# Top-16 cross attention: where VectorE normalises the other half of the tokens

### What does this kernel compute?

```python
def _ln(x):
    m = x.mean(-1, keepdims=True)
    v = jnp.mean((x - m) ** 2, axis=-1, keepdims=True)
    return (x - m) * jax.lax.rsqrt(v + EPS)

x = x + g_msa * self_attn(_ln(x) * (1 + sc_msa) + sh_msa)        # window attention
h = _ln(x) * (1 + sc_mca) + sh_mca
q = (h @ w_q + b_q).reshape(B, L, H, D)                          # k, v: from the context, 77 rows
scores = jnp.einsum('bqhd,bkhd->bhqk', q, k) / 4
top_s, top_i = jax.lax.top_k(scores, 16)
attn = jax.nn.softmax(top_s, axis=-1)
x = x + g_mca * (einsum('bhqk,bhqkd->bqhd', attn, v[top_i]) @ w_co + b_co)
x = x + g_mlp * (swiglu(_ln(x) * (1 + sc_mlp) + sh_mlp))
```

### What was edited?

Two `norm` stages have a top-16 call directly behind them: that of the tokens b = 1 ahead of the first call and that of b = 0 (for the gated MLP) ahead of the second. In both, VectorE still takes mean and variance at the old place, but it writes `xn` behind the first of the four starting units of selection instead of ahead of it. The streams of the other engines, GpSimd's among them, keep their order.

```diff
--- before.py
+++ after.py
@@ -301,6 +301,8 @@
 
         relaxed = [s for s, following in zip(sched, sched[1:]) if s[0] == "norm" and following[0] == "attn" and following[1] != "t2"]
 
+        late = [s for s, following in zip(sched, sched[1:]) if s[0] == "norm" and following[0] == "attn" and following[1] == "t2"]
+
         def xn_sem(i, b):
 
             return "xn_pool" if ("norm", i, b) in relaxed else "xn_dve"
@@ -1280,13 +1282,20 @@
                 for t in range(TB):
                     ins_ = dve.bn_aggr(mv[:, t, :], stats[:, t, :])
                 ins_.then_inc(sem("mv"), mark("mv", i, b))
-                if ("norm", i, b) not in relaxed:
-                    if prev >= 0:
-                        filled(dve, (*ln_calls[prev], CC - 1))
-                    dve.wait_ge(sem("rstd"), at("rstd", i, b))
-                    for t in range(TB):
-                        dve.tensor_scalar(xn[:, t, :], x[:, b * TB + t, :], mv[:, t, 0:1], rstd[:, t:t + 1],
-                                          ALU.subtract, ALU.mult).then_inc(sem(xn_sem(i, b)), mark(xn_sem(i, b), i, b, t))
+                if ("norm", i, b) in late:
+                    norms_ahead.append((i, b))
+                elif ("norm", i, b) not in relaxed:
+                    normalized_tokens(i, b)
+
+            def normalized_tokens(i, b):
+
+                prev = ln_calls.index(("ln", i, b)) - 1
+                if prev >= 0:
+                    filled(dve, (*ln_calls[prev], CC - 1))
+                dve.wait_ge(sem("rstd"), at("rstd", i, b))
+                for t in range(TB):
+                    dve.tensor_scalar(xn[:, t, :], x[:, b * TB + t, :], mv[:, t, 0:1], rstd[:, t:t + 1],
+                                      ALU.subtract, ALU.mult).then_inc(sem(xn_sem(i, b)), mark(xn_sem(i, b), i, b, t))
 
             def turn(i, b):
 
@@ -1398,7 +1407,12 @@
                     linked(dve.reciprocal(rec[:, 0:16], tq[:, :, D]))
                     linked(dve.tensor_tensor(tq[:, :, 0:D], tq[:, :, 0:D], rec[:, 0:16].unsqueeze(2).to_broadcast([P, 16, D]), ALU.mult))
 
-                side(start)
+                if kind == "top" and norms_ahead:
+                    side(start[:1])
+                    normalized_tokens(*norms_ahead.pop())
+                    side(start[1:])
+                else:
+                    side(start)
                 if norms_ahead:
                     ln(*norms_ahead.pop())
                 steps = steps_of(kind)
```

### Where does the old version spend its time?

One profiled execution on the slowest core, in us unless ns is written; L12 is line 12 of the kernel. 1 busy time (PEld: TensorE's weight loads), 2 busy tenths in 40 slices (PEclk: granted clock), 3 DMA queues, 4 the chain that ended last, 5 costly groups with the idle time before them and its releaser, 6 DMA issues. The chain is left out here.

```text
span 1846.4 us, 25586 instructions
## 1 busy us (share of the span) xinstructions
PE 1340.2 (73%) x9181; PEld 705.9 (38%) x9181; DVE 1250.7 (68%) x3124; ACT 679.2 (37%) x820; POOL 526.3 (29%) x388
## 2 busy tenths in 40 slices
PE   2586857778677786779875664545547998999996
PEld 2432611112211123325554443323324556655565
DVE  8567399883888857665547567996996874434443
ACT  0243126666066672245413241322332211334431
POOL 6344035001030013332307453763762700000000
PEclk9765869999689996759986866557558999899998
DMA  5422601000500003411043613003003200000000
GB/s 175 118 61 52 140 9 58 7 5 24 99 4 7 7 7 84 95 24 30 1 101 80 141 22 72 1 13 68 1 10 123 69 0 13 1 1 12 12 12 12
DMA packets 57855, 81.73 MB, mean 44 GB/s; under 512 B 18557, under 2 KB 29058, under 8 KB 57474
## 3 DMA queue, kind: packets, MB, share of 16 engines
q1 hardware_dynamic: 43906, 55.09, 12.1%
q10 hardware_dynamic: 10272, 13.47, 4.3%
q0 software_dynamic: 3552, 11.54, 2.1%
HBM read 52.05 MB, written 17.25 MB: 38 GB/s over the span
## 5 line engine op out<-in xcount | busy, mean ns | idle before, releaser
L1045 ACT ACTIVATE area<-psum 128x1024 f32<-128x1024 f32 (+1 forms) x352 | 346.2, 1028 | 367.5 <-PE psum L711 308.4
L1328 DVE TENSOR_REDUCE mhalves<-psum 128x2 f16<-128x1024 f32 x256 | 306.8, 1224 | 36.9 <-PE psum L657 31.1
L738 PE MATMUL psum<-area,vs 128*32 128x512 f32 (+1 forms) x1408 | 231.6, 738 | 10.1 <-ACT area L1045 5.5
L711 PE MATMUL psum<-qs,ks 49*128 49x512 f16 (+1 forms) x640 | 138.7, 445 | 67.3 <-DVE mhalves L1328 25.0
L1664 POOL TENSOR_SCALAR vare<-mv 128x8 f32<-128x8 f32 x16 | 3.9, 246 | 579.7 <-DVE mv L1281 579.7
L657 PE MATMUL psum<-ks,qs 49*128 49x512 f16 x512 | 108.1, 422 | 73.5 <-ACT area L1045 49.0
L518 PE MATMUL psum<-ht,wm 128*128 128x512 f16 x576 | 129.6, 386 | 14.3 <-ACT area L1069 8.4
L699 PE MATMUL psum<-identf,vs 128*77 128x128 f32 x256 | 63.7, 429 | 97.6 <-POOL vs L1728 97.6
L711 PEld LDWEIGHTS psum<-qs,ks 49*128 49x128 f16 (+1 forms) x640 | 31.9, 104 | 260.5 <-issue 113.0
L1700 POOL MEMSET qs<- 1x4096 uint32 x10 | 35.0, 3502 | 327.9 <-PE psum L711 310.5
L1330 DVE TENSOR_REDUCE m<-psum 128x8 f16<-128x616 f32 (+1 forms) x96 | 88.3, 936 | 49.8 <-PE psum L665 48.8
(11 more groups left out here) (209 smaller groups left out, 2443.6 us busy)
## 6 DMA issues: line engine op xcount, KB each, us to landing
scratch<-area SPq DMA_DIRECT2D x28, 512.0 KB, 5.7
ht<-onorm SPq DMA_DIRECT2D x288, 32.0 KB, 2.0
qs<-scratch SPq DMA_DIRECT2D x60, 128.0 KB, 4.3
qs<-scratch ACTq DMA_DIRECT2D x60, 128.0 KB, 4.3
ks<-scratch SPq DMA_DIRECT2D x24, 128.0 KB, 4.1
ks<-scratch ACTq DMA_DIRECT2D x24, 128.0 KB, 7.3
stage<-in_L_xcond_w_m_dram POOLq DMA_DIRECT2D x12, 256.0 KB, 3.1
stage<-in_L_xcond_e_w_dram POOLq DMA_DIRECT2D x12, 256.0 KB, 3.1
```

What stands on the lines that cost most here:

```text
L711: mm = pe.matmul(sl[k][0:nk, j * 512:(j + 1) * 512], ks[lo:lo + HALF, 2 * p + j, at_:at_ + nk], qs[lo:lo + HALF, p, qh * 512:(qh + 1) * 51 ...
L738: mm = pe.matmul(o[32 * c:32 * c + 32, :], vs[0:nk, vt, 2 * p + j, :], e[qh][0:nk, j, :], start=(kt == 0), stop=(kind != "self" or kt == T ...
L1045: act.activation(pr[0:nk, n % RP, :], src[0:nk, :], ACT.Exp, scale=SCALE).then_inc(free(("s", a, b, i)), 1)
L1328: dve.tensor_reduce(mhalves[:, p % 2, n, :, t:t + 1], src, AX.X, ALU.max, negate=True).then_inc(free(("p1", a, b, p, u)), 1)
```

### What were the times without the change?

| | |
|---|---|
| measured runs | 1848.65, 1852.78, 1846.01 us |
| the profiled execution | 1848.23 us, its span 1846.4 us |
| granted TensorE clock, mean | 0.815 |
| busy share of the span | TensorE 73%, VectorE 68%, ScalarE 37%, GpSimd 29% |
| the two top-16 calls lie at | about 1138 to 1250 us and 1281 to 1395 us |
| inside the first (1144 to 1241 us, 97.0 us) | VectorE busy 95.04 us, GpSimd 68.05, TensorE 46.49, ScalarE 33.17 |

### What was expected?

VectorE was taken to bound the top-16 calls; no gain from rstd and about 3.4 us lost per call through GpSimd's delay gave 6.8 us (0.37%) for two calls: 1855.4 us, range 1850 to 1861 us.

### What happened to the run time?

The edit hardly moved the run time (+0.34%).

The changed kernel took 1858.08 us (median of 17 runs, 1852.14 to 1866.62) against 1851.36 us (17 runs, 1846.01 to 1863.34) for the kernel before on the same chips: a ratio of 1.0034, 95% interval 1.0020 to 1.0047. By the ratio that is 6.3 us slower, 3.7 to 8.7 by the interval (the two medians lie 6.7 us apart). The forecast was 6.8 us.

A forecast was written before the change was run, and what follows sets the result against it.

The forecast's parts named there:

- The time for rstd is not won, because the first unit waits for ScalarE's copy.: VectorE before the first unit: the 2.28 us wait for rstd is replaced by about 2.5 us for ScalarE's copy.
- From the end of the normalised tokens to the first masked product GpSimd needs 10.25 us, with no slack to give.: GpSimd, first unit: hardly idle for 10.25 us; tokens about 6.2 us later put the product's end at 1154.9.
- A loss of 3.4 us per call.: VectorE's third unit waits for the first masked product, losing about 3.4 us in each top-16 call, 6.8 us for two.
- VectorE bounds the rest of the call, so nothing gives the loss back.: Rest of each top-16 call: VectorE is busy nearly without a gap, so the 3.4 us loss stays.
- the strongest counter-argument: Later engines absorb the delay: VectorE has about 2 us of gaps per call, call ends await transfers; 1849 us.
- The third unit's wait for its copy is hidden in the wait for the product.: Third unit: ScalarE's copy comes late, behind the difference and the 0.72 us exponential, but within the same wait.
- A shift in TensorE's granted clock could move the time either way.: Stages behind the calls: a clock shift could move the time as much either way.

### Why was the prediction right?

The time was forecast at 1855.4 us, 6.8 us over the kernel before; the measured loss is 6.3 us (ratio 1.0034, interval 1.0020 to 1.0047; 1858.08 us beside 1851.36 us).

**The main cause** is GpSimd's order of work. GpSimd waits for the normalised tokens and adds the output bias to x before it comes to the first unit of top-16 selection. The change lets VectorE write these tokens 6.8 us later in the first call and 5.4 us in the second, behind its first unit, and left GpSimd's stream as it was, so GpSimd's whole chain moved back by as much. The third unit uses the first one's buffers, so VectorE stood still ahead of it, until ScalarE's copy could be made, and inside it, until the first masked product was there: 2.22 and 0.95 us in the first call, 2.22 and 0.94 us in the second. Two runs show it from both sides. With GpSimd given the first unit's work ahead of the bias addition, and the unit's mask held until the tokens were written, the changed order on VectorE took 1849.64 us beside 1849.32 us for the kernel before (ratio 0.9996, 0.9975 to 1.0016). With VectorE's old order and GpSimd delayed by 6.34 us in each of the two calls, the kernel took 1.0037 times as long as before (1.0013 to 1.0061), a loss as large as the change's.

Point by point:

- *The time for rstd is not won, because the first unit waits for ScalarE's copy.* Right. Forecast was a wait of 2.5 us per call in place of 2.28 for rstd; the trace shows 3.11 and 1.70 us, 4.81 together against 4.54 us for rstd before: nothing won in sum, though the second call alone won 0.56 us. What held the copy was ScalarE's issuing of six transfers, 2.74 us, right ahead of it. With these issues behind the first two copies, and GpSimd's first unit ahead of its bias addition, VectorE's wait was gone; but GpSimd's mask then ran beside the normalising and slowed it by 2.04 us per call, so that nearly the whole gain went there, and the kernel, at 0.9988 (0.9964 to 1.0011), can't be told from the one before.
- *From the end of the normalised tokens to the first masked product GpSimd needs 10.25 us, with no slack to give.* Right to 0.01 us: 1150.08 to 1160.34 us in the trace after. With 19.1 us more work on GpSimd ahead of the first units the two calls grew by another 18.5 us.
- *A loss of 3.4 us per call.* By the start of the fourth unit, counted from the end of the statistics, VectorE is 4.08 us later in the first call and 2.67 us in the second, 6.75 us together against the 6.8 forecast. The two calls differ just as their waits for the first copy do (by 1.41 us), and the forecast took one wait for both, so its value for each call (3.4 us) fits only as their mean. Over the whole stretches of the two calls it is 4.09 and 2.15 us.
- *VectorE bounds the rest of the call, so nothing gives the loss back.* Right. From the fourth unit to the next norm the first call takes 117.06 us before and 117.07 after. In the second it is 114.09 and 113.58 us, but the difference lies behind the last unit, where VectorE waits for TensorE and the profiled executions of the two kernels and their five variants scatter from 33.53 to 34.82 us without following the delay (33.68 us with almost none, 33.53 us with the longest). So it isn't shown that later engines took up any of the loss, as the strongest counter-argument had it.
- *The third unit's wait for its copy is hidden in the wait for the product.* Right for the sum: the product comes last and sets when the unit goes on. In the trace the wait is split, 2.22 us for the copy ahead of the unit and 0.95 us for the product inside it, so a reader of the waits meets the copy first, though by the rows an earlier copy alone would bring nothing, as the product ends at 1160.34 us either way (no run tries it).
- *A shift in TensorE's granted clock could move the time either way.* Not separated from the loss. In 29 runs of the kernel before, the mean granted clock lies between 0.803 and 0.817, the slowest run (1865.28 us) has the lowest, and a line through them falls by 1.3 us per 0.001. Their mean is 0.8102, that of the 17 runs of the changed kernel 0.8095. An estimate from these is that about 1 us of the 6.3 could go with the clock; whether it does, no run shows.

What the runs leave open: with the first unit's work moved ahead of the bias on GpSimd, but its mask beside VectorE's normalising, the kernel took 1.0046 times as long as before (1.0028 to 1.0064), 5.2 to 11.9 us over the kernel before, while its trace shows only 3.6 us in the two calls. The slower normalising (4.71 instead of 2.67 us, twice) is in those 3.6 us. By the estimate above the clock (mean 0.8092) could account for about 1.3 us more. Where the other microseconds of the timed runs lie isn't shown; its profiled execution, at 1853.08 us, was also the fastest of its twelve.

### What carries over to other kernels?

Moving an instruction back on the engine that produces a value moves everything that stands behind the wait for that value on an engine that works through its own instructions in program order. Before the move, look up every engine that waits for the value, measure from its arrival to the next thing that the first engine needs in return, and compare the delay with the slack there. Here the tokens came 6.8 and 5.4 us later in the two calls, the product had been ready 2.8 us ahead of its use (1148.7 against 1151.5 us before the change), and about the rest was lost: 4.1 and 2.7 us. And a wait that goes away is worth only the distance to the next one: here the wait of 2.28 us for rstd hid a wait for a copy, which then showed with 3.11 and 1.70 us, so there was nothing to win.

### What did the runs show of the hardware?

Work of GpSimd in SBUF slows some VectorE instructions and not others. VectorE's float32 `TENSOR_SCALAR` of 128 x 256 from SBUF to SBUF has a median of 407 ns. Beside GpSimd's mask (1.78 us, one input) and masked product (1.48 us, two inputs) the eight of them took 4.71 us instead of 2.67. Of the three that started during the mask one took 783 ns, one 400 and one 822; beside the product one took 1645 ns. With GpSimd held until they had ended, all were within 395 to 422 ns. The `MAX8` and `MATCH_REPLACE8` of a unit kept their 5.96 us although GpSimd was busy for some 4.5 us of each. The Trainium skill ("SBUF — State Buffer", "SBUF: two separate sides") says that VectorE and GpSimd share a pair of ports as an exclusive lock, which the one that comes first holds for its whole instruction while the other waits, and that only VectorE instructions in a two-port mode or with two inputs in SBUF contend for it. This case's trace agrees in part. The slowest instruction began at 1141.26 us, took 1.2 us more than the median and ended at 1142.91 us, 0.15 us behind the masked product (1141.28 to 1142.76 us), and the selection's instructions weren't slowed at all. But of the instructions during the mask (1139.42 to 1141.20 us) two ended before it did, one of them with its usual 400 ns, which a lock held for the whole of it wouldn't have let through; there the measurement decides. In which mode any of them ran, no row shows.
